# Eight-head attention: queries from the raw activations, moved weight work, and moved filler products

**Profile.** How to read it: one execution, slowest core, us unless ns; L and a number is a source line. 1 busy time by engine, 2 the same in 40 slices (tenths; PEclk the granted TensorE clock), 3 DMA queues, 4 the chain that set the end, 5 groups by cost and what they waited for, 6 DMA issues and landing times.

```text
span 241.2 us, 4050 instructions
## 1 busy us (share of the span) xinstructions
PE 206.1 (85%) x1424; PEld 147.2 (61%) x1428; DVE 186.5 (77%) x513; ACT 136.7 (57%) x258; POOL 74.5 (31%) x104
## 2 busy tenths in 40 slices
PE   6988796988899777788899879668999999998895
PEld 3764454744887633354489467545767888774375
DVE  3389899989973579997547988986896888477882
ACT  6467896657566565880343543543566755643740
POOL 5052250146499767003302710244020002021300
PEclk9999999999799979999999999999999999999999
DMA  5464402322221000000000000000000000000003
GB/s 165 120 174 122 125 1 28 31 12 15 15 15 11 0 0 0 0 3 0 1 3 0 1 0 3 0 0 0 3 0 1 3 0 3 0 3 0 0 0 87
DMA packets 25874, 5.69 MB, mean 24 GB/s; under 512 B 17806, under 2 KB 25599, under 8 KB 25855
## 3 DMA queue, kind: packets, MB, share of 16 engines
q1 hardware_dynamic: 25855, 5.45, 11.5%
HBM read 4.23 MB, written 0.52 MB: 20 GB/s over the span
## 4 chain that ended last, share of the span: by engine, by line
PE 45%; DVE 29%; POOL 10%; ACT 10%; issue 5%; ACTq 0%; DVEq 0%; POOLq 0%
PE OB L2157 7%; PE SB L1874 6%; PE TB L2131 5%; PE SB L2118 3%; DVE hm L1139 3%; ACT H L1105 2%; DVE H L1483 2%; DVE HQ L1667 2%; DVE H L1289 2%; DVE HQ L1676 2%; PE OB L1874 2%; DVE f4a L1139 2%; DVE HC L1674 2%; PE OB L2391 1%; PE OB L2475 1%
## 5 line engine op out<-in xcount | busy, mean ns | idle before, releaser
L1874 PE MATMUL SB<-identb 128*128 128x512 bf16 x126 | 32.8, 379 | 1.8 <-ACT H L1105 1.1
L2157 PEld LDWEIGHTS OB<-VC,HQ 128*128 128x128 f32 x240 | 29.5, 201 | 2.0 <-ACT HQ L734 1.2
L2157 PE MATMUL OB<-VC,HQ 128*128 128x81 f32 (+2 forms) x240 | 30.2, 283 | 0.2
L734 ACT ACTIVATE HQ<-TB 128x512 f32<-128x512 f32 (+1 forms) x36 | 18.9, 527 | 19.3 <-PE TB L2131 18.7
L599 POOL TENSOR_SCALAR veps<-meanvar 128x4 f32<-128x4 f32 x11 | 3.3, 301 | 77.9 <-DVE meanvar L1144 77.9
L1361 DVE TENSOR_REDUCE mxu<-SB 128x8 f32<-128x616 f32 x24 | 18.0, 793 | 7.2 <-PE SB L2118 7.2
L1874 PEld LDWEIGHTS SB<-identb 128*128 128x128 bf16 x126 | 11.9, 99 | 11.2 <-issue 2.5
L2131 PE MATMUL TB<-ident,SP 128*128 128x128 f32 x120 | 17.4, 276 | 1.4
L1367 DVE TENSOR_TENSOR SP<-SB,mxu 128x616 f32<-128x616 f32 x24 | 18.0, 791 | 0.0
L2131 PEld LDWEIGHTS TB<-ident,SP 128*128 128x128 f32 x120 | 13.4, 143 | 4.4 <-issue 4.2
L1874 PE MATMUL OB<-identb 128*128 128x512 bf16 x39 | 14.0, 450 | 2.2 <-POOL identb L591 2.2
(11 more groups left out here) (400 smaller groups left out, 523.6 us busy)
## 6 DMA issues: line engine op xcount, KB each, us to landing
X<-in_x SPq DMA_DIRECT2D x2, 256.0 KB, 3.4
C<-in_ctx SPq DMA_DIRECT2D x2, 154.0 KB
WF<-in_L_ffn_w_gate SPq DMA_DIRECT2D x2, 128.0 KB, 3.0
WF<-in_L_ffn_w_up SPq DMA_DIRECT2D x2, 128.0 KB, 2.2
WF<-in_L_ffn_w_gate SPq DMA_DIRECT2D x1, 256.0 KB, 2.8
WF<-in_L_ffn_w_up SPq DMA_DIRECT2D x1, 256.0 KB, 3.2
WF<-in_L_ffn_w_down SPq DMA_DIRECT2D x1, 256.0 KB, 3.7
WIN<-in_L_ffn_W_in SPq DMA_DIRECT2D x1, 256.0 KB
```

Of the source, the lines that this page charges most:

```text
L734: act(dst, src, ACT.Copy).then_inc(name, 1)
L1874: mm(bank_[:, :], identb[:, :], identb[:, :].unsqueeze(1).to_broadcast([P, 4, P]), start=True, stop=True)
L2157: last = mm(copies_of(hd, i, at, k), PTT[:, u % 2, i * hd.ch + c, :], vc[:, u * hd.ub + i, c, 0:k].unsqueeze(1).to_broadcast([P, hd.copies ...
```

**Old kernel.**

| | before |
|---|---|
| time, median of 3 runs | 243.58 us (243.38 to 243.65) |
| the profiled execution, its own time | 243.36 us |
| its span in the profile | 241.2 us |
| granted TensorE clock, mean of the span | 0.986 |
| PE busy | 206.1 us (85%) |
| DVE busy | 186.5 us (77%) |
| ACT busy | 136.7 us (57%) |
| POOL busy | 74.5 us (31%) |
| granted clock, 54 to 64, 64 to 70, 80 to 90 us | 0.91, 0.86, 0.83 |

**Reference program.**

```python
x = x + jnp.tanh(g_ffn[0]) * _L0_ffn_ref(_layernorm(x, axis=-1), ...)
x = x + jnp.tanh(g_xattn[1]) * _L1_xattn_ref(_layernorm(x, axis=-1), ctx_1024, ctx_1024, ...)
x = x + jnp.tanh(g_ffn[1]) * _L1_ffn_ref(_layernorm(x, axis=-1), ...)

# _L1_xattn_ref, H = 8
q = (queries @ Wq + bq).reshape(B, L, H, -1)
k = (keys @ Wk + bk).reshape(B, S, H, -1)
v = (values @ Wv + bv).reshape(B, S, H, -1)
A = jax.nn.softmax(scale * jnp.einsum('blhe,bshe->bhls', q, k), axis=-1)
out = jnp.einsum('bhls,bshd->blhd', A, v).reshape(B, L, -1) @ Wo + bo

# _L1_ffn_ref, the activations' rounding
scale = 127.0 / jnp.clip(jnp.max(jnp.abs(x), axis=-1, keepdims=True), 1e-05)
xq = jnp.clip(jnp.round(x * scale), -128.0, 127.0) / scale
```

**Change tried.** Eight heads now take their queries from X itself: WQ1 is multiplied by `centre` and scaled once, the bias is added as a product of a constant row with each batch's deviation on a diagonal (`DSTD`), and the exponential multiplies by the inverse deviation. DVE's two normalisations of that block go. The sixteen-head keys are formed and copied earlier, and the other half of their values later, between the first transposes and the first queries. The five fillers ahead of the transposes and three behind the first queries go; five new ones stand ahead of the third scores. ScalarE's Relu of the late weights follows their Abs at once. POOL's powers for the next block's first half stand ahead of the last steps on the late weights, and these wait for that half's codes. DVE makes these codes ahead of the last division, and TensorE and ScalarE transpose and copy them ahead of the last heads and outputs. Of nine fillers ahead of the last block's maximum four are left. Declarations of tiles and semaphores are left out below.

```diff
 UPDATES = [2, 2, H1.units, B, 2, 2, H3.units, 3]
-PLAIN = (0, 6)
+PLAIN = (0, 2, 6)
 XR = [sum(UPDATES[:l]) for l in range(9)]
...
         bq1 = sb("bq1", [P, 1])
-        bq1s = sb("bq1s", [P, 1])
+        BQ = SG[:, 3584:3584 + P]
+        DSTD = [SG[:, 3072:3584].rearrange("p (b t) -> p b t", b=HB),
+                HQ[:, 2816:3328].rearrange("p (b t) -> p b t", b=HB)]
         bk1 = sb("bk1", [P, 1])
...
             block_keys(H1, KT1, KB1, hmask1, s_kb1, 2)
-            rsqrt(2, 0)
-            rsqrt(2, 1)
-
-            def add_bias(row, gate, normalised):
+            for g in range(2):
+                b = slice(g * HB, (g + 1) * HB)
+                eng.wait_ge(s_ln_aggr, HB * (4 + g + 1))
+                step(v.tensor_scalar(veps[:, b], meanvar[:, b, 1], EPS, None, ALU.add))
+                settle()
+                v.tensor_tensor(dtiny[:, b], veps[:, b], plus_half[:, b], ALU.pow).then_inc(s_std, 1)
+                v.tensor_tensor(rstd[:, b], veps[:, b], minus_half[:, b], ALU.pow).then_inc(s_rstd, 1)
+
+            def add_bias(row, gate, name, count):
...
                 settle()
-                eng.wait_ge(s_z_ready, normalised)
+                eng.wait_ge(name, count)
                 v.tensor_tensor(X[:, :, :], X[:, :, :], row[:, :].unsqueeze(1).to_broadcast([P, B, P]),
...
             eng.wait_ge(s_gates_act, 1)
-            add_bias(bo1, 1, z_count(2, 1))
+            add_bias(bo1, 1, s_zt_psum, ZTN[2] + 2)
...
             settle()
-            for op in (ALU.add, ALU.subtract):
-                for t in (win, wout):
-                    step(v.tensor_tensor(t, t, rnd[:, :].to_broadcast([P, 4 * P]), op))
-                settle()
+            for t in (win, wout):
+                step(v.tensor_tensor(t, t, rnd[:, :].to_broadcast([P, 4 * P]), ALU.add))
+            rsqrt_and_guard(3, 0, 1e-5 / 127.0, s_f1_tiny)
+            eng.wait_ge(s_z_q, 1)
+            settle()
+            for t in (win, wout):
+                step(v.tensor_tensor(t, t, rnd[:, :].to_broadcast([P, 4 * P]), ALU.subtract))
+            settle()
             v.tensor_tensor(WOUTd[:, :, :], WOUT[:, :, :],
                             wouts[:, :].unsqueeze(2).to_broadcast([P, 4, P]), ALU.mult).then_inc(s_win_code, 1)
-            rsqrt_and_guard(3, 0, 1e-5 / 127.0, s_f1_tiny)
             rsqrt_and_guard(3, 1, 1e-5 / 127.0, s_f1_tiny)
...
             rounded_wf1(2)
-            eng.wait_ge(s_winr_psum, 1)
-            evac(WINT[:, :, :], cols(SBK[0]), s_winr)
+            eng.wait_ge(s_wlate_psum, 1)
+            evac(WINT[:, :, :], cols(SBK[0]), s_wlate)
             eng.wait_ge(s_wf0_psum, 2)
...
                  OB[1][0:S, :].rearrange("p (k e) -> p k e", e=H3.e), s_v)
+            def third_keys(g):
+                eng.wait_ge(s_kt_psum, g + 3)
+                evac(half(KT3, g), SBK[g][:, 0:HB * S].rearrange("p (b s) -> p b s", s=S), s_kt)
+
+            third_keys(0)
+            eng.wait_ge(s_wlate_psum, 2)
+            act(WQ1[:, :], TB[0][:, 0:P], ACT.Copy, scale=float(H1.e) ** -0.5).then_inc(s_wlate, 1)
+            act(BQ, TB[0][:, P:2 * P], ACT.Copy, scale=float(H1.e) ** -0.5).then_inc(s_wlate, 1)
+            third_keys(1)
             for n in range(5):
...
                      (TBb[0], TBb[1], SBK2b)[k][:, 0:HT].rearrange("p (b d) -> p b d", d=P), s_wf1t)
-            for g in range(2):
-                eng.wait_ge(s_kt_psum, g + 3)
-                evac(half(KT3, g), SBK[g][:, 0:HB * S].rearrange("p (b s) -> p b s", s=S), s_kt)
-            eng.wait_ge(s_v_psum, 4)
-            evac(V3[:, HB:B, :, 0:H3.e].rearrange("p b h e -> p (b h) e"),
-                 SBK[3][0:S, :].rearrange("p (k e) -> p k e", e=H3.e), s_v)
             nc.scalar.preload_act_table(ACT.Exp)
-            act(bq1s[:, :], bq1[:, :], ACT.Copy, scale=float(H1.e) ** -0.5).then_inc(s_act_step, 1)
...
                     src = cols((TB[0] if l == 2 else SBK[1], OB[1])[g])
-                    if qbias is not None:
-                        eng.wait_ge(s_act_step, 1)
-                        act(half(QT, g), src, ACT.Identity, bias=qbias, scale=qscale).then_inc(s_qt, 1)
+                    if l == 2:
+                        evac(half(QT, g), src, s_qt)
                     else:
...
+                def deviations(g):
+                    eng.wait_ge(s_std, g + 1)
+                    for i in range(HB):
+                        act(DSTD[g][:, i, :], ident[:, :], ACT.Copy,
+                            scale=dtiny[:, g * HB + i:g * HB + i + 1]).then_inc(s_dstd, 1)
+
                 inputs(0)
+                if l == 2:
+                    eng.wait_ge(s_v_psum, 4)
+                    evac(V3[:, HB:B, :, 0:H3.e].rearrange("p b h e -> p (b h) e"),
+                         SBK[3][0:S, :].rearrange("p (k e) -> p k e", e=H3.e), s_v)
+                    deviations(0)
                 queries(0)
...
                     inputs(1)
+                    deviations(1)
                 else:
...
                     if k < hd.units:
-                        if l == 6:
-                            eng.wait_ge(s_rstd, 2 * l + k // HB + 1)
+                        eng.wait_ge(s_rstd, 2 * l + k * hd.ub // HB + 1)
                         for i in range(2):
+                            b = k * hd.ub + i * (hd.ub - 1)
                             eng.wait_ge(s_a_sub, 2 * n + i + 1)
                             part = SP[:, k % 2, hd.piece_at(i):hd.piece_at(i) + PIECE]
-                            if l == 6:
-                                act(part, part, ACT.Exp, scale=rstd[:, k:k + 1]).then_inc(s_a_exp, 1)
-                            else:
-                                act(part, part, ACT.Exp).then_inc(s_a_exp, 1)
+                            act(part, part, ACT.Exp, scale=rstd[:, b:b + 1]).then_inc(s_a_exp, 1)
                     if k == 0 and l == 2:
                         queries(1)
-                    if k == 1 and l == 2:
-                        eng.wait_ge(s_wf2_abs, 1)
-                        act(W2A, W2A, ACT.Relu, bias=minus_rh[:, 0:1]).then_inc(s_wf2_abs, 1)
                     if k == 0 and l == 6:
...
                         act(W2A, W2N, ACT.Abs, scale=4194304.0).then_inc(s_wf2_abs, 1)
+                        eng.wait_ge(s_wf2_abs, 1)
+                        act(W2A, W2A, ACT.Relu, bias=minus_rh[:, 0:1]).then_inc(s_wf2_abs, 1)
...
                 less_mean(3, 0)
-
-            def silu_table():
-                nc.scalar.preload_act_table(ACT.Silu)
-
-            attention(2, H1, float(H1.e) ** -0.5, bq1s[:, 0:1], bv1[:, 0:1], 0, early_f1, silu_table)
-
...
                 evac(half(ZCT, g), TBb[g][:, 0:HT].rearrange("p (b d) -> p b d", d=P), s_zct)
+
+            def silu_and_codes():
+                nc.scalar.preload_act_table(ACT.Silu)
+                z_codes_transposed(0)
+
+            attention(2, H1, None, bv1[:, 0:1], 0, early_f1, silu_and_codes)
...
-            z_codes_transposed(0)
             less_mean(3, 1, range(HB, HB + 1))
...
                 tt(half(X, g), half(TMP, g), half(X, g), ALU.add).then_inc(s_x_ready, 1)
-                if g == 1:
-                    normalise(2, 0)
                 stats_of(2, g, XR[1] + g + 1)
...
             step(absmax(w2a, WF2[:, :, :]))
-            normalise(2, 1)
...
-            inverse_of_half = [0, 0]
-
             def first_half_f1():
-                inverse_of_half[0] = z_inverse(0, z_scale(0, largest_z(0)))
-
-            def codes_f1():
-                z_codes(0, z_times(0, inverse_of_half[0]))
-                gate_factor1(0)
-
-            attention(2, H1, 0, first_half_f1, codes_f1, weights_between)
+                z_codes(0, z_times(0, z_inverse(0, z_scale(0, largest_z(0)))))
+
+            attention(2, H1, 0, first_half_f1, lambda: gate_factor1(0), weights_between)
             limits1(0)
...
-            def keys(wk):
-                for g in range(2):
+            def keys(wk, batches):
+                for g in batches:
                     mm(SBK[g][:, 0:HB * S], wk, half(CT, g).rearrange("p b s -> p (b s)"),
...
                 last = tr(SBK[0][:, c * P:(c + 1) * P], WIN[:, c, :], ident[:, :])
-            last.then_inc(s_winr_psum, 1)
+            last.then_inc(s_wlate_psum, 1)
             eng.wait_ge(s_v, 2)
             values_of(W3T[:, 2, :], OB[1], 0)
-            keep_busy(3, TB[0])
+            eng.wait_ge(s_kt, 2)
+            eng.wait_ge(s_wlate, 1)
+            keys(W3T[:, 1, :], (0,))
             global_max(1)
-            keep_busy(3, SBK[2])
+            mm(TB[0][:, 0:P], centre[:, :], WQ1[:, :], start=True, stop=True)
+            mm(TB[0][:, P:2 * P], bq1[:, 0:1].to_broadcast([P, P]), ident[:, :], start=True,
+               stop=True).then_inc(s_wlate_psum, 1)
+            eng.wait_ge(s_h_ready, 6)
+            keys(W3T[:, 1, :], (1,))
+            eng.wait_ge(s_wlate, 3)
             def transposed_wf1(k):
...
-            eng.wait_ge(s_h_ready, 6)
-            eng.wait_ge(s_winr, 1)
-            keys(W3T[:, 1, :])
```

(52 more changed lines are left out.)

**Effect.** The kernel now needs 1.8% less time.

The changed kernel takes 239.01 us (median of 4 runs, 238.89 to 239.54) against 243.53 us before in the same session: ratio 0.9819, 95% interval 0.9802 to 0.9836, 4.5 us faster. 238.4 us was forecast, with 236.9 to 240.5 as its range.

The account below looks back on a forecast made before the run. Two chains were taken to bound it: the second attention's path to its maxima, and POOL's late weight rounding holding the square root for the next codes. 243.6 - 4.5 - 0.7 = 238.4 us, range 236.9 to 240.5.

Parts of the forecast that it names:

- Maxima of the first unit 1.5 us earlier: Second attention's head: queries from X start before normalisation, removing about 2 us; maxima about 1.5 us earlier, an estimate.
- The half microsecond that the forecast gave back for the bias: Second attention's head: deviations, four small products and ScalarE's extra copies take half a microsecond from the 2 us removed.
- Five fillers hold the clock: Before the third scores: TensorE's 1.56 us wait filled, value products at 122 instead of 208 ns, worth about 1.7 us.
- Units behind 2.4 us earlier: Second attention, units after the first: about 2.4 us earlier, after ScalarE's longer block and POOL's and DVE's times take part.
- The power stops mattering: POOL's square root for the next stage's codes: its end moves from 81.87 to about 77 and no longer holds them.
- DVE's first product 4.5 us earlier: Next stage: first DVE product at about 83.4 instead of 87.90, 4.5 us in all, head and middle included.
- VectorE is full for 15 us, so the gain carries through: Behind DVE's first product of the next stage: DVE is full for 15 us, so the 4.5 us carries through.
- The end: Fillers before the last block's maximum, nine cut to four: at most 0.9 us to be had, taken as 0.7 us.
- The danger named: Fillers removed at head and end let the clock fall; 80 value products at 208 ns lose 6.8 us: 245.2; slower 0.04.

**Why the prediction held, and where its terms were off.**

The forecast was 238.4 us and the time is 239.01, 4.5 us faster where 5.1 was predicted. The main cause of the gain is POOL's power. The next block's codes are guarded by a power of one half; it had stood behind 7.4 us of late weight work (73.1 to 80.5 us), and VectorE's codes and the attention's last division and update waited for it. With only that put back, the changed kernel took 241.73 us (ratio 0.9945 to the kernel before, against 0.9819), and the next block's first product on VectorE (DVE) came 2.42 us later. Such differences are counted in each trace from one mark near 39 us. In the kernel before, the first and the last of that weight work, and VectorE's wait:

```profile
73.08 1.04 POOL L670 TENSOR_TENSOR WIN<-WINT,wini 128x512 f32<-128x512 f32 x1
...
79.44 1.04 POOL L678 TENSOR_TENSOR WOUTd<-WOUT,wouts 128x512 f32<-128x512 f32 x1
...
81.89 0.16 DVE L1442 SCALAR_TENSOR_TENSOR qd<-am,dtiny 128x4 f32<-128x4 f32 x1 [1.80 <-POOL dtiny L609]
```

TensorE's five fillers and the new head (queries from X itself, with the keys, values and fillers moved around them) come behind it, about equal: without the fillers the changed kernel took 240.17 us and that product came 1.28 us later, with the old head it took 240.24 us and the product came 0.73 us later. The parts are not a plain sum: in the kernel before the same five fillers saved 1.63 us of value products and nothing of the time (243.56 us against 243.1), since the power ended at the same moment. The early power alone, in the kernel before, was not run, and neither were the earlier Relu and the four fillers at the end each by itself.

Point by point:

- Maxima of the first unit 1.5 us earlier, an estimate from the rows: measured 1.52. What it is worth was smaller: only 0.77 us reach the third maxima. VectorE now waits 0.66 us for the second scores (it did not wait there before). On TensorE these now stand behind the second half's eight bias products (53.98 to 55.03): from that half's query products to the second scores it is 2.58 us (53.03 to 55.61) where it was 1.86 (55.30 to 57.16). The half microsecond that the forecast gave back for the bias was counted once, ahead of the first maxima, and the second half takes it again. With the old head put back the first product of the block behind came 0.73 us later.
- Five fillers hold the clock in the 1.56 us wait ahead of the third scores and save 1.7 us of the first unit's value products: measured 4.08 to 2.45 us, 1.63. At 63 to 66 us the granted clock was 0.55 and 0.66 in the two traces without the fillers and 1.00 where the wait was filled. The Trainium skill, in "TensorE: Matmul & The Clock Gate", part 1, says that the clock is gated by how busy the array was lately and has two levels; the traces agree.
- Units behind 2.4 us earlier: 2.40 at the second unit's transposes, then 2.10 and 2.57.
- The power stops mattering: it does; it is ready 1.07 us before VectorE asks for it (76.27 against 77.34).
- DVE's first product 4.5 us earlier: this is the term that was mis-sized, 3.44 us measured. The forecast had the block's first product on TensorE (the gate product) release it. That product does come early (81.14 in the trace), but ScalarE's SiLU stands behind its centring of the fifth batch, which needs the statistics of the attention's last update (82.39):

```profile
81.14 0.38 PE L2252 MATMUL SB<-WF1T,ZCT 128*128 128x512 bf16 x1
...
82.61 0.40 ACT L920 ACTIVATE Z<-X,meanvar 128x128 f32<-128x128 f32 x1 [2.06 <-DVE meanvar L1163]
...
82.92 0.67 ACT L1007 ACTIVATE SG<-SB,gs 128x512 f32<-128x512 f32 x1
```

  So the end of the attention sets it, and the early codes bring nothing: with them put back behind the division the time was 239.08 us (ratio 0.9826). A SiLU ahead of that centring was not tried.
- VectorE is full for 15 us, so the gain carries through: it failed in part; 0.70 us were given back (16.77 us from that first product to the block's last weight step before, 17.47 after). VectorE's operations in this stretch are the same and in the same order in both traces, so the place of the loss can be read. 0.44 us are one tiny operation that now falls beside POOL's blocking of the keys (last section). 0.22 us are a wait ahead of VectorE's seventh product in the block: the new, denser start leaves TensorE at 1.55 busy of 3 us at 87 to 90, and the granted clock falls to 0.63 at 90 to 93. With seven more fillers there it stayed at 1.00, and that wait and 0.22 us of the stretch were gone.
- The end: at most 0.9, taken as 0.7: with four fillers instead of nine the product with the maximum comes 0.71 us earlier, and 0.60 of that is left at the kernel's last update.
- The danger named, that without the removed fillers the clock falls in all four units and costs 6.8 us (80 times 0.086 is 6.9), did not come: the granted clock is 1.00 from 40 to 87 us and from 110 us to the end, and each unit's twenty value products take 2.34 to 2.46 us.

So 5.2 us were summed, and from the mark to the kernel's last update 3.35 us are gained. The medians differ by another 1.2 us that the forecast did not count: about 0.4 lie outside the span, and 0.8 ahead of the mark in the profiled pair (last section). So the closeness of the total is partly luck.

**What to carry to other kernels.**

Before filling a wait to hold the clock, look what the engine behind is waiting for: 1.63 us of faster products were worth nothing until the chain on the slow engine was moved. A small operation that a critical engine waits for belongs ahead of bulk work on its queue, and the bulk work can be split around it. When an order is changed so that one input of a step is early, check the other inputs of that step; here the early codes, against the same kernel with the codes late, brought the gate product 0.98 us forward and made the last update 0.41 us later, and SiLU, which stood behind both, began within 0.11 us of the same time.

**What the runs showed of the hardware.**

An operation on 128 x 4 elements with two inputs in SBUF took 215 ns on VectorE before and 672 ns after, on the same shapes. In the changed kernel both of them run while POOL reads and writes SBUF (WIN and WOUT from 78.98 to 81.02, KB from 85.61 to 91.57). The timeline after, the second of them and POOL's run:

```profile
90.94 0.66 DVE L1475 SCALAR_TENSOR_TENSOR gs<-qd,wneg,rstd 128x4 f32<-128x4 f32 x1
...
85.61 5.96 POOL L620 TENSOR_TENSOR KB<-A,hmask 128x308 f32<-128x308 f32 x8
```

Where POOL was idle the same operation kept its short time: in the kernel before, and in the changed kernel with the codes put back behind the last division, where its first instance ran at 80.95 and POOL stood idle from 77.7 to 81.12.

```profile
84.75 0.22 DVE L1459 SCALAR_TENSOR_TENSOR gs<-qd,wneg,rstd 128x4 f32<-128x4 f32 x1
```

```profile
80.95 0.21 DVE L1475 SCALAR_TENSOR_TENSOR gs<-qd,wneg,rstd 128x4 f32<-128x4 f32 x1
```

The Trainium skill, in "SBUF — State Buffer", section "Who interferes with whom", says that a VectorE instruction with two SBUF inputs contends with a GpSimd instruction that reads SBUF and that the later one blocks. The traces agree, in time and in size: both slow instances end within 0.03 us of the end of a POOL instruction (81.04 and 81.02, 91.60 and 91.57), and the added 0.46 us is within one 0.74 us step of POOL's run (5.96 us for eight). Only the second instance costs time here; behind the first VectorE had to wait 0.30 us for TensorE anyway. The kernel before has such a case too, a smaller operation (128 x 2) of 0.71 us at 91.14 that takes 0.15 us after; there the operation behind it takes 0.54 us instead of 0.15, so these two nearly cancel.

The first 39 us vary from execution to execution with the same code. Three traces with the code of before in that part reach the mark at 39.21, 38.14 and 39.38 us, five with that of the change at 38.44, 39.06, 39.07, 38.59 and 38.23. Where they part, TensorE's two fillers near 6 us run at half pace in some and at full pace in others, though the granted clock reads 1.00 from 6 to 7 us in both traces of the pair; the kernel before, then the changed one:

```profile
6.74 1.06 PE L1874 MATMUL OB<-identb 128*128 128x512 bf16 x2
```

```profile
6.12 0.59 PE L1884 MATMUL OB<-identb 128*128 128x512 bf16 x2
```

In all eight traces it goes together: the four in which the two fillers took 0.59 us reach the mark by 38.59, the four in which they took 0.73 to 1.06 us at 39.06 or later. This accounts for 0.77 us of the profiled pair. Whether a kernel tends to one of these starts, so that it also shifts the medians, these runs leave open.

The time of an execution is longer than its span, by 2.16 us before (243.36 and 241.2) and by 1.79 us after (238.89 and 237.1). That is not chance: in all executions on record of kernels with the old head it is 2.10 to 2.21 us, and with the new head 1.75 to 1.91 us in all but one (2.10). So about 0.4 us of the timed gain go with the new head and lie outside the span, where no record shows a cause.
